# A third score slot, segment sums in SBUF and another unit order in a fused attention layer

**Profiler page.** One profiled execution on the slowest core, in us unless ns is written; L12 is line 12 of the kernel. 1 busy time (PEld: TensorE's weight loads), 2 busy tenths in 40 slices (PEclk: granted clock), 3 DMA queues, 4 the chain that ended last, 5 costly groups with the idle time before them and its releaser, 6 DMA issues.

```text
span 333.4 us, 5268 instructions; the slowest of 8 cores (329.0 to 333.4 us)
## 1 busy us (share of the span) xinstructions
PE 301.7 (90%) x2032; PEld 95.3 (29%) x2032; DVE 167.9 (50%) x333; ACT 264.2 (79%) x291; POOL 55.8 (17%) x97
## 2 busy tenths in 40 slices
PE   8576999999999996999999799999999999999790
PEld 8223243323122221222322222222222122323660
DVE  6769868741405989522016990400175734612850
ACT  0746678789999994898998889999999999887120
POOL 2121204930204527011001000200000001000420
PEclk9789899999999996999999999999999999999797
DMA  6700020203039313002000300120000000000201
GB/s 144 226 1 3 0 82 1 58 23 81 0 87 283 107 47 80 2 1 71 11 2 0 79 2 0 41 39 2 1 2 1 0 2 0 2 0 2 63 31 38
DMA packets 14302, 13.46 MB, mean 40 GB/s; under 512 B 1776, under 2 KB 14008, under 8 KB 14272
## 3 DMA queue, kind: packets, MB, share of 16 engines
q1 hardware_dynamic: 13856, 12.81, 13.7%
q10 hardware_dynamic: 416, 0.26, 0.4%
HBM read 9.31 MB, written 3.67 MB: 39 GB/s over the span
## 4 chain that ended last, share of the span: by engine, by line
PE 57%; ACT 13%; DVE 13%; issue 10%; DMA 3%; POOL 1%; SPq 1%; DVEq 0%; POOLq 0%; ACTq 0%
PE banks L1141 25%; PE banks L1124 16%; ACT probs L1029 12%; PE banks L1175 3%; PE banks L1211 2%; PE banks L1189 2%; DMA xin<-in_x 2%; PE banks L1076 2%; PE banks L1217 1%; PE banks L1204 1%; PE banks L1307 1%; DVE probs L747 1%; DVE parts L642 1%; DVE parts L639 1%; DVE stats L599 1%
## 5 line engine op out<-in xcount | busy, mean ns | idle before, releaser
L1029 ACT ACTIVATE probs<-banks 128x1024 f32<-128x1024 f32 x256 | 247.1, 1026 | 32.1 <-PE banks L1124 29.8
L1141 PE MATMUL banks<-probs,vs 128*32 128x512 f32 x1024 | 138.6, 615 | 5.8 <-DVE probs L747 5.8
L1124 PE MATMUL banks<-qs,ks 49*128 49x512 f16 x512 | 98.4, 389 | 6.4 <-ACT probs L1029 4.3
L1124 PEld LDWEIGHTS banks<-qs,ks 49*128 49x128 f16 x512 | 24.4, 92 | 145.1 <-ACT probs L1029 114.7
L747 DVE TENSOR_TENSOR probs<-probs,allowed 128x576 f32<-128x576 f32 (+2 forms) x36 | 25.7, 715 | 17.8 <-ACT probs L1029 17.4
L1141 PEld LDWEIGHTS banks<-probs,vs 128*32 128x32 f32 x1024 | 20.6, 108 | 36.8 <-issue 31.5
L511 POOL TENSOR_TENSOR square<-qk_f 128x512 f32<-128x512 f32 x12 | 13.4, 1115 | 100.7 <-DVE qk_f L696 100.3
L696 DVE TENSOR_SCALAR qk_f<-banks,bias_qk 128x512 f32<-128x512 f32 x10 | 7.5, 751 | 30.5 <-PE banks L1175 30.5
L1175 PE MATMUL banks<-xt,ws 128*128 128x512 f16 x60 | 19.4, 394 | 0.1
L708 DVE SCALAR_TENSOR_TENSOR vs<-banks,bias_v 128x128 f32<-128x128 f32 x32 | 7.1, 284 | 20.1 <-PE banks L1189 20.0
L642 DVE SCALAR_TENSOR_TENSOR parts<-qk_f,parts 128x512 f16<-128x512 f32 x12 | 16.2, 1351 | 0.4
(11 more groups left out here) (161 smaller groups left out, 220.7 us busy)
## 6 DMA issues: line engine op xcount, KB each, us to landing
ks<-k_parts SPq DMA_DIRECT2D x42, 64.0 KB, 2.5
xin<-in_x SPq DMA_DIRECT2D x5, 512.0 KB, 9.9
k_parts<-parts SPq DMA_DIRECT2D x7, 256.0 KB, 2.6
qs<-q_parts SPq DMA_DIRECT2D x18, 64.0 KB, 2.4
q_parts<-parts SPq DMA_DIRECT2D x3, 256.0 KB, 2.4
w_qkv<-in_w_qkv_t SPq DMA_DIRECT2D x1, 512.0 KB, 9.0
out<-xin SPq DMA_DIRECT2D x1, 512.0 KB, 3.5
out<-xin SPq DMA_DIRECT2D x4, 128.0 KB, 1.7
```

Source lines behind the costliest of these rows:

```text
L1029: act.activation(probs[:, u % RING, 2 * slot:2 * slot + 2].rearrange("p c q -> p (c q)"), scores[:, 2 * slot:2 * slot + 2].rearrange("p c ...
L1124: last = pe.matmul(scores[:, 2 * slot + e], ks[rows, pair, kb * P:(kb + 1) * P], qs[rows, pair, qc * CHUNK:(qc + 1) * CHUNK], start=True, ...
L1141: last = pe.matmul(outs[32 * c:32 * c + 32, side], vs[:, kb, at:at + 2 * HD], probs[:, u % RING, c], start=(kb == 0), stop=(kb == KBS - 1))
```

**Timings so far.**

| what | value |
|---|---|
| median of three runs | 335.42 us |
| profiled execution: time, span of the slowest core | 335.22 us, 333.4 us |
| TensorE busy | 301.7 us (90%) |
| ScalarE busy, VectorE busy | 264.2 us (79%), 167.9 us (50%) |
| first exponential begins | 26.89 us |
| last weighings of values end | 306.9 us |
| matmuls of the q and k, v and output projections | 19.4, 15.0, 8.1 us busy |
| granted TensorE clock, mean | 0.963 of full speed |

**Computes.**

```python
# x: (4, 2048, 256); 16 heads of 16; WINDOW = 16
def attn(x):
    qkv = x @ in_proj_weight.T + in_proj_bias
    q, k, v = split heads of qkv
    scores = (q / sqrt(16)) @ k.T
    blocked = (j <= i) & (j >= i - WINDOW)      # the recent keys are the ones left out
    probs = softmax(where(blocked, -inf, scores))
    return (probs @ v) @ out_proj_weight.T + out_proj_bias
x = x + attn(layernorm(x))
x = x + tanh(layernorm(x) @ weight @ aux_weight1 @ aux_weight2 + bias)
```

**Change tried.**

- The scores get three slots (six banks) instead of two; the last two banks serve by turns for outputs and for spare work: while one holds the outputs of a segment, the other takes the spare jobs one at a time.
- The units are ordered in 14 segments, each one side of one query chunk over 4, 8 or 16 key blocks. At the end of a segment VectorE copies its outputs to SBUF, or adds them to the partial sum there.
- Values are weighed four units behind the scores (three, then two, near the end), after both score slots of a unit instead of between them.
- The spare jobs stand at other units; the second query chunk is projected before key chunks 2 and 3.
- Prologue: on chip only the first two pairs of query rows and of key rows are prepared, the others of the first chunks go through DRAM as the later ones do; half of the first normalisation goes to ScalarE; the table for the square root is loaded ahead; loads and constants are issued in another order, and the first value projection stands between the other first products.
- Tail: only one side's outputs remain to be taken, the sums of all four tiles are inverted at once, GpSimd's addition of the first chunk's result stands behind the statistics of the last, and the check over the partitions is a transpose on TensorE instead of a reduction on GpSimd.

```diff
+SCORE_SLOTS = 3
+OUT_BANKS = (6, 7)
+SEGMENTS = ((0, 0, 0, 0, 4), (0, 0, 1, 0, 4), (0, 0, 0, 4, 4), (0, 0, 1, 4, 4),
+            (0, 1, 0, 0, 8), (0, 1, 1, 0, 8), (0, 0, 0, 8, 8), (0, 0, 1, 8, 8), (0, 1, 0, 8, 8), (0, 1, 1, 8, 8),
+            (1, 0, 0, 0, 16), (1, 0, 1, 0, 16), (1, 1, 0, 0, 16), (1, 1, 1, 0, 16))
+UNIT_ORDER = [(qc, hg, kb0 + i, side) for hg, qc, side, kb0, kbs in SEGMENTS for i in range(kbs)]
+SEGMENT_START = [sum(segment[-1] for segment in SEGMENTS[:g]) for g in range(len(SEGMENTS) + 1)]
...
-QK_ORDER = ((Q, 0, 0), (K, 0, 0), (K, 1, 0), (K, 2, 0), (K, 3, 0), (Q, 1, 0), (Q, 0, 1), (K, 0, 1), (K, 1, 1),
+QK_ORDER = ((Q, 0, 0), (K, 0, 0), (K, 1, 0), (Q, 1, 0), (K, 2, 0), (K, 3, 0), (Q, 0, 1), (K, 0, 1), (K, 1, 1),
             (K, 2, 1), (K, 3, 1), (Q, 1, 1))
...
-    (("qk", 2), (2, 2, 2, 3, 3, 3)),
-    (("v", 0, 1), (4,) * 4 + (5,) * 4),
-    (("v", 1, 0), (6,) * 4 + (7,) * 4),
-    (("turn", 2, 0), (7,) * 4),
-    (("turn", 2, 1), (8,) * 4),
-    (("qk", 3), (9, 9, 9, 10, 10, 10)),
-    (("turn", 3, 0), (11,) * 4),
-    (("turn", 3, 1), (12,) * 4),
-    (("v", 2, 0), (13,) * 4 + (14,) * 4),
...
+    (("qk", 2), (3,) * 6),
+    (("qk", 3), (5, 5, 5, 6, 6, 6)),
+    (("v", 1, 0), (8, 8, 8, 9, 9, 9, 10, 10)),
+    (("turn", 2, 0), (12,) * 4),
+    (("turn", 2, 1), (13, 13, 14, 14)),
+    (("v", 0, 1), (16, 16, 16, 17, 17, 17, 18, 18)),
...
-    p, i = divmod(u, PASS_UNITS)
-    return (p % QCHUNKS, p // QCHUNKS, *divmod(i, SIDES))
+    return UNIT_ORDER[u]
+
+
+def lag(u):
+
+    return 4 if u < 104 else 3 if u < 123 else 2
+
+
+def weighed_at(u):
+    return u + lag(u)
...
+def spare_bank(work, at):
+
+    if work == ("turn", 1, 1):
+        return OUT_BANKS[0]
+    g = sum(at[0] >= switch(g) for g in range(1, len(SEGMENTS)))
+    return OUT_BANKS[1 - g % 2]
+
...
         banks = ctx.enter_context(nc.psum_tensor("banks", [P, 8, CHUNK], F32))
-        scores, outs = banks[:, 0:4], banks[:, 4:6]
-        tail_x2, tail_pre = scores[:, :, 0:EMB], scores[:, :, EMB:]
-        spare = [banks[:, 7], banks[:, 6]]
...
+        def score_banks(slot):
+            first = 2 * (slot % SCORE_SLOTS)
+            return banks[:, first:first + 2]
...
                 sp.dma_start(stash[hg, :, :, tokens], parts[:, n % 2]).then_inc(parts_out[n % 2], 16)
-                sp.wait_ge(parts_out[n % 2], n // 2 * 16)
+                sp.wait_ge(parts_out[n % 2], (n // 2 + 1) * 16)
+                pairs = slice(SLOTS if n < QK_FIRST else 0, PAIRS)
                 for e in range(2):
                     for r in range(len(parts_of)):
                         rows = slice(e * HALF_P + r * HD, e * HALF_P + (r + 1) * HD)
                         src = stash[hg, :, parts_of[r], tokens].rearrange("(u e d) t -> e d u t", e=2, d=HD)[e]
-                        sp.dma_start(rows_of[rows, hg * PAIRS:(hg + 1) * PAIRS, tokens], src).then_inc(
-                            qk_in[which, c, hg], 16)
+                        sp.dma_start(rows_of[rows, hg * PAIRS:(hg + 1) * PAIRS, tokens][:, pairs], src[:, pairs]
+                                     ).then_inc(rows_in[n % ROWS_IN], 16)
...
-            pool.wait_ge(squashed, 1)
-            pool.tensor_tensor(pre, pre, x2[0], ALU.add).then_inc(first_result_done, 1)
             for t in range(TPC):
                 column = slice(t, t + 1)
                 pool.wait_ge(f_stats_done, 2 + t)
                 finished(pool.tensor_tensor(f_var_eps[:, column], f_mean_var[:, t, 1:2], keep["eps"][:, column], ALU.add))
                 pool.tensor_tensor(f_rstd[:, column], f_var_eps[:, column], keep["minus_half"][:, column], ALU.pow
                                    ).then_inc(f_rstd_done, 1)
-
-            pool.wait_ge(checked, 1)
-            pool.partition_all_reduce(any_bad[:], any_bad_here[:], P, bass.bass_isa.ReduceOp.max).then_inc(all_bad, 1)
+            pool.wait_ge(squashed, 1)
+            pool.tensor_tensor(pre, pre, x2[0], ALU.add).then_inc(first_result_done, 1)
+
...
+            def evacuate(g):
+
+                hg, qc, side, kb0, _ = SEGMENTS[g]
+                dve.wait_ge(summed, SEGMENT_START[g + 1])
+                if kb0 == 0:
+                    dve.tensor_copy(raw[:, qc, side], banks[:, out_bank(g)]).then_inc(out_free, 1)
+                else:
+                    dve.wait_ge(out_free, g)
+                    dve.tensor_tensor(raw[:, qc, side], raw[:, qc, side], banks[:, out_bank(g)], ALU.add
+                                      ).then_inc(out_free, 1)
...
             act.wait_ge(consts, 2)
+            act.activation(exp_primer[:, 0:1], keep["eps"][:, 0:1], ACT.Sqrt)
+            act.wait_ge(perm_cleared, 2)
+            act.wait_ge(ident_ready, P // SQUARE)
+            pick_rows()
...
-                                   scores[:, 2 * slot:2 * slot + 2].rearrange("p c q -> p (c q)"),
+                                   score_banks(2 * u + slot).rearrange("p c q -> p (c q)"),
...
-            def score(u, slot):
...
+            def score(u, i):
                 qc, hg, kb, side = unit(u)
...
-                pair = hg * PAIRS + side * SLOTS + slot
+                    pe.wait_ge(exped, slot - SCORE_SLOTS + 1)
+                pair = hg * PAIRS + side * SLOTS + i
                 for e in range(2):
                     rows = slice(e * HALF_P, e * HALF_P + FAST_ROWS)
-                    last = pe.matmul(scores[:, 2 * slot + e], ks[rows, pair, kb * P:(kb + 1) * P],
+                    last = pe.matmul(score_banks(slot)[:, e], ks[rows, pair, kb * P:(kb + 1) * P],
                                      qs[rows, pair, qc * CHUNK:(qc + 1) * CHUNK], start=True, stop=True)
                 last.then_inc(scored, 1)
 
...
             def weigh(u):
                 qc, hg, kb, side = unit(u)
-                if kb == 0 and u >= PASS_UNITS:
-
-                    pe.wait_ge(out_free, (u // PASS_UNITS - 1) * SIDES + side + 1)
+                g = segment_of(u)
+                begin, end = u == SEGMENT_START[g], u + 1 == SEGMENT_START[g + 1]
+                if begin:
+
+                    work = last_work_in(out_bank(g), lambda n: SPARE_WORK[n][1][-1] < weighed_at(u))
+                    if work is not None:
+                        pe.wait_ge(spare_emptied, work + 1)
+                    if g >= 2:
+
+                        pe.wait_ge(out_free, g - 1)
...
-                    last = pe.matmul(outs[32 * c:32 * c + 32, side], vs[:, kb, at:at + 2 * HD], probs[:, u % RING, c],
-                                     start=(kb == 0), stop=(kb == KBS - 1))
+                    last = pe.matmul(banks[32 * c:32 * c + 32, out_bank(g)], vs[:, kb, at:at + 2 * HD], probs[:, u % RING, c],
+                                     start=begin, stop=end)
                 last.then_inc(summed, 1)
...
-                bank = spare[number % 2]
+                bank = banks[:, SPARE_BANK[number]]
...
 
-                    if number >= 2:
-                        pe.wait_ge(spare_emptied, number - 1)
-                    elif number == 1:
-                        pe.wait_ge(dve_rows, 2)
+                    work_there = last_work_in(SPARE_BANK[number], lambda n: n < number)
+                    if work_there is not None:
+                        pe.wait_ge(spare_emptied, work_there + 1)
+                    segment_there = last_segment_in(SPARE_BANK[number], SPARE_WORK[number][1][0])
+                    if segment_there is not None:
+                        pe.wait_ge(out_free, segment_there + 1)
...
             for u in range(UNITS):
-                due = [v for v in (u - LAG, u - FIRST_LAG) if v >= 0 and v + lag(v) == u]
                 score(u, 0)
-                for v in due:
-                    if v % PASS_UNITS:
-                        weigh(v)
                 score(u, 1)
-                for v in due:
-                    if v % PASS_UNITS == 0:
+                for v in range(u):
+                    if weighed_at(v) == u:
                         weigh(v)
                 work_beside(u)
-            for u in range(UNITS - LAG, UNITS):
-                weigh(u)
+            for u in range(UNITS):
+                if weighed_at(u) >= UNITS:
+                    weigh(u)
 
...
+            pe.wait_ge(checked, 1)
+            pe.transpose(all_of_bad, any_bad_here[:], ident[:]).then_inc(all_bad, 1)
```

More of the change, by code:

```diff
@@ L77 @@
 QK_BUFFERS = 3
+ROWS_IN = 4
 PARTS = 3
@@ new lines @@
+    (("v", 0, 1), (16, 16, 16, 17, 17, 17, 18, 18)),
+    (("qk", 4), (20, 20, 21, 21, 22, 22)),
+    (("turn", 3, 0), (23, 23, 24, 24)),
+    (("turn", 3, 1), (25, 25, 26, 26)),
[6 rows of a table added]
+    (("norms", 1), (52, 52)),
[3 rows of a table added]
+    (("out", 0, 0, 0), (63, 64)),
+    (("out", 0, 0, 1), (65, 66)),
[3 rows of a table added]
+    (("out", 1, 0, 0), (79, 79)),
+    (("out", 1, 0, 1), (80, 81)),
+    (("fold", 0), (85, 86, 87, 88)),
+    (("fold", 1), (90, 91, 92, 93)),
+    (("out", 0, 1, 0), (110, 111)),
+    (("out", 0, 1, 1), (112, 113)),
@@ L156, in unit, with segment_of, switch, out_bank @@
```

(151 more changed lines are left out.)

377 lines of the change are left out of this document (194 added, 183 removed), and 24 rows, old and new, of the table SPARE_WORK.

**Estimate beforehand.** It took TensorE's some 253 us, against ScalarE's 240, plus some 10 of waits to bound the stage at 263. From 335.4 us it took 17 (stage), 3 (prologue) and 3 (tail), giving 312 us, range 301 to 323.

**Effect.** Faster: a run takes 4.1% less time than it did.

The changed kernel takes 321.3 us (320.4 to 324.0) against 335.4 us, a ratio of 0.959 with a 95% interval of 0.951 to 0.967. It is faster by 14 us, where 23 were forecast; 312 us was the likeliest time, 301 to 323 us the range.

What follows compares the result with a forecast made beforehand.

Steps and rivals of the forecast that it cites:

- this coupling: Stage of the units: with two slots, a late score product leaves ScalarE idle at once, losing some 27 us.
- the slack that the prediction named: Score slots: the added slot gives about 0.94 us of slack between TensorE and ScalarE.
- No TensorE work goes away: Stage of the units: the change removes no TensorE work, so its some 253 us remain.
- 17 us were forecast: Stage of the units: from 280 us to 263 us, 17 us saved.
- 253 us of TensorE: Stage: scores and weighings 196 us, projections 19.4, 15.0 and 8.1, turns, folds and feed-forward about 15 (estimate).
- 10 of remaining waits: Stage: some 10 us of waits left on top of TensorE's 253 us, giving 263 us.
- The 27 us between 280 and 253: Stage before the change: some 27 us lost to coupling between TensorE and ScalarE.
- The feared way to the slower side: One spare bank, emptied by VectorE: 1 us stall for each of 36 jobs, 348 us; slower at all 0.04.
- 3 us each: Prologue: four row sets on chip, not eight, and early table load, some 3 us; tail: 2 us plus 1.
- the 2 us forecast: Tail: moving GpSimd's addition behind frees VectorE's first spreading copy (2.32 us, like copy 0.29), saving 2 us.
- The 1 us for the earlier check: Tail: the check done earlier saves 1 us more.

**Why the direction held and the size did not.**

**The main cause of the 14 us is the third score slot.** The changed kernel takes 321.3 us; with two slots and all else of the change it takes 334.9 us, as long as the kernel before (335.4). In parts: the prologue gave 4.9 us and the tail 1.3, the third slot took 12.2 us off the stage of the units (284.4 to 272.2, the time from the first exponential to the copy of the last outputs), and the rest of the change had added 4.6 to it (279.8 in the kernel before). The prediction said that with two slots a late score product leaves ScalarE idle at once, and that the stage loses by this coupling. That step held. The run with two slots shows the coupling from both sides: ScalarE idles 39.2 us for scores (28.2 with three), and TensorE waits 9.8 us for exponentials (0.4 with three).

**What the slot buys is more than the slack that the prediction named.** It took the slack, one exponential of 0.94 us, for the gain, and mentioned in passing that both score pairs of a unit stay together. With three slots and the weighing put back between the pairs the kernel takes 327.4 to 328.8 us: of what the third slot is worth, a third (by the stages, 3.9 of 12.2 us) to a half (by the times, 6 to 8 of 13.6) comes only with doing the pairs one behind the other. Together they take 0.53 us, apart 0.32 each, and the busy time of the score products is 83.0 us instead of 96.9; the ends of matmuls are modelled, and counted by start times, with 172 of the 256 pairs alone in that run, the difference is some 7 us, an estimate. With two slots the place is worth nothing (334.9 against 335.7 us), and TensorE waits more for the exponentials that read the banks of its next pair, 9.8 us against 5.6. "No TensorE work goes away" was therefore wrong: the matmuls are the same, the time that they hold TensorE is not.

**The stage was mis-sized: 17 us were forecast for it, 7.6 came.** The forecast was 253 us of TensorE and 10 of remaining waits, 263; measured are 272.2 (medians of the cores). The 27 us between 280 and 253 were put down to coupling, which was too much. The 253 us price the pairs of every unit together, at 0.53 us, but in the kernel before 172 of the 256 pairs stand alone, which makes some 8 us more of TensorE, an estimate from the start times. And its first 28 exponentials take 37.0 us, 9 more than 28 at the pace of 1.01 us found below; with the change they take 36.9. So only some 10 us were left for the coupling, and the slow beginning, which the change does not touch, could be read in the trace of before. Of the forecast's own sum, two terms failed.

- The 10 us of waits. Key rows go through DRAM to their places, and the prediction named the new order (key chunks 2 and 3 at units 32 and 36 instead of 16 and 24) without pricing that way. But the projections moved as well: for chunk 3 they end 6 units ahead of its first use (units 30 and 36, 70 and 76 for the two halves of the heads), where the kernel before had 8 and 21 units; for chunk 1 it is 5 in both. TensorE waited three times for rows, 7.5 us, where the kernel before waits once, 0.5 us. Each time a stretch at the lower clock follows: a weighing of 1.93 us where 1.07 is usual. With the scores of those units reading rows that were already there, the kernel took 316.9 us, 4.4 us less, and the stage 267.4 us. That is how much the late rows cost; about 13 us had been expected of them on the way, and this too was too much.
- What was left. In that same run the first 28 exponentials took 37.4 us, the 228 behind them 1.01 us each. At that pace 28 take 28.3 us, so the beginning alone costs 9 us over it, and 256 take 258 us, not 253; TensorE sets this pace, with 224.5 of those 230.1 us busy. Pace, beginning and late rows give 258 + 9 + 5 = 272 us. So the allowed 10 us of waits were used up by the beginning, the pace was forecast 5 us too low, and the late rows stood in no term.

**At key chunk 1 one wait hides another.** When the rows are there, the weighing waits 3.82 us for values behind a slow normalisation on VectorE, and ScalarE idles 5.32 us, about as much as with the late rows (3.62 and 1.97 us). When VectorE empties the values first, the next layernorm transposes wait instead, 2.80 us on one core, until VectorE has done the normalisation and the copy of a segment's outputs behind it; the stage is 266.9 instead of 267.4 us. What TensorE would need there is, by this, both of them earlier or faster; that was not tried.

**The feared way to the slower side did not decide.** The single bank for spare jobs (transposes, projections, folds, output products) was to cost up to 1 us for each of 36 jobs. In the trace of the changed kernel TensorE's longest waits are those for key rows (7.5 us in three); those for VectorE at transposes and projections in the stage are 0.8 to 1.2 us each, 4.2 us in all. Without the third slot, though, and with the weighing between the pairs as before, the rest of the change made the stage 3.6 us longer than it was (283.4 against 279.8), so new order, spare table, single bank and the weighing four units behind brought nothing together. One part of it did help, by the waits: weighings wait for VectorE's masking 0.5 us instead of 5.8; but the waits for key rows took the place of that.

**Prologue and tail.** Forecast were 3 us each; that their sum came out, 6.2 for 6, is luck. The prologue gave 4.9: the first exponential begins at 21.0 us instead of 25.9; what each of its changes gave was not isolated. The tail gave 1.3. VectorE's copies that spread the inverted sums did become fast, 0.50 us for both where the first alone had taken 2.32, and the way from the copy of the last outputs to the first transpose of a normalised tile fell by the 2 us forecast, from 10.0 to 7.7 us (medians of the cores). The 1 us for the earlier check did not come: in the kernel before the check ended within 0.1 us of the last addition (median), so there was nothing to gain. And from the last addition to the end it now takes 7.9 us instead of 7.0. GpSimd's addition of 2.34 us, moved behind, meets VectorE's check (1.77 us where 0.16 was usual), but that check ends 2.1 us ahead of the last addition, so the check is not what ends last. What moved along with the addition is the store of the first chunk's result, 512 KB, issued 9 us ahead of the end instead of 22; whether it is the cause was not isolated.

**What to carry to other kernels.**

When two engines hand work to each other and both are nearly full, count the buffers between them before the order of the work: with two slots no place of the weighing helped, with three the pairing gave a third to a half of the gain. Before a gap between two engines' sums is put down to coupling, look how the loss lies over the stage: 9 us of it here stood in the first 28 of 256 exponentials, and the change left them as they were. Price a reordering by the whole way of the data (projection, split, DRAM, rows), from the unit that starts it to the unit that first needs it, and look for a second wait behind the one that you take away. And compare stages core by core: the end of a kernel can move by more than the effect that is looked for.

**What the runs showed of the hardware.**

- VectorE and GpSimd hold each other up. Four normalisations of 128x256 take 1.38 us by themselves and 4.99 us beside GpSimd's squares and their sums; an instruction on five elements took 1.77 us beside an addition of 2.34, ending 0.03 us behind it, and 0.16 without. A normalisation that reads PSUM took its usual 0.55 us beside the same addition. The other way round, a GpSimd addition of 128x4 took 0.77 us beside VectorE's masking, and 0.20 without. "Advanced Engine Details and Errata" of the Trainium skill, section "VectorE Performance Modes", says that the second SBUF port of VectorE is shared with GpSimd, and that GpSimd's instructions and those of VectorE that use both ports block each other. The traces agree on the blocking; which port an instruction used they do not show.
- The sparse tail can lose TensorE's clock on some cores and not on others: with the same instructions it took 30.0 us on five cores and 25 on three, the clock granted from 300 us on being 0.50 on one of the five and 0.79 on one of the three. That made one kernel 4 us slower (320.6 against 316.9 us) at a stage half a microsecond shorter. What decides which core loses it stays open.
